# First score stacks formed by products on repeated weight columns, in a style-modulated attention kernel

### What is the reference?

```python
x0 = x
x = x * s1[:, None, :]
mu = jnp.mean(x, axis=-1, keepdims=True)
var = jnp.mean(jnp.square(x - mu), axis=-1, keepdims=True)
x = (x - mu) * jax.lax.rsqrt(var + 1e-5)
# dcoef(w, s) = rsqrt(einsum('oi,bi->bo', w**2, s**2) + 1e-8)
q = heads(jnp.einsum('bsh,oh->bso', x, q_weight) * q_dc[:, None, :])
k = heads(jnp.einsum('bsh,oh->bso', x, k_weight) * k_dc[:, None, :])
v_flat = jnp.einsum('bsh,oh->bso', x, v_weight) * v_dc[:, None, :] * s2[:, None, :]
attn = jax.nn.softmax(jnp.einsum('bhqd,bhkd->bhqk', q, k) * d ** -0.5, axis=-1)
out = jnp.einsum('bhqk,bhkd->bhqd', attn, heads(v_flat)).transpose(0, 2, 1, 3).reshape(B, S, H)
out = jnp.einsum('bsh,oh->bso', out, w_weight) * w_dc[:, None, :]
skip = jnp.einsum('bsh,oh->bso', v_flat, u_weight) * u_dc[:, None, :]
return x0 + out + skip
```

### What does the change do?

For pair 0, the weights of its two heads are written with every column three times, in stack order (`WTd`, and their squares, `WTsqd`, for the scale). A product on these columns gives the query or key in all three rows of its stack at once; `split_dup` then forms the high or low part of each row by a mask (`mark`) and writes the stack itself, without a transfer. This holds for the first 512 queries and for all keys of pair 0. The other 512 queries still go by transfer. The plain products of the first group come in `beside_first`, between pair 0's first scores, now in units of 256 columns; `BESIDE_BLOCKS` gives their number behind every two blocks. Four query units of the second group follow the first turn; its key units stand first in `rest`, and the units `wu` and `m` move behind the products of the last group. The pieces of the first group are stored in two parts: the 32 channels of pair 1, then, behind the load of pair 1's stacks, the 64 channels of pairs 2 and 3. GpSimd now takes the low parts of the first 512 queries and of the keys, in two halves of 512 columns. The second half of the tokens is turned by the ordinary units ("xt", 2) and ("xt", 3), emptied on ScalarE.

```diff
-FIRST_UNIT = 2
+FIRST_UNIT = 0
...
+        DW = HH * P
+        dup_full = early[:, 2048:2048 + 3 * 512].rearrange("p (u t) -> p u t", u=3)
+        dup_high = early[:, 3584:3584 + 3 * 512].rearrange("p (u t) -> p u t", u=3)
+        WTd = early[:, 5120:5120 + 2 * DW].rearrange("p (w a h) -> p w a h", w=2, a=HH)
+        WTsqd = early[:, 5120 + 2 * DW:5120 + 4 * DW].rearrange("p (w a h) -> p w a h", w=2, a=HH)
...
-        opening = [("wt", Q), ("wt", K), ("xt", 0), ("xt", 1), ("qk", 0, Q, 0), ("qk", 0, K, 0),
-                   ("wt", V), ("qk", 0, K, 1), ("qk", 0, Q, 1)]
-        FIRST_BESIDE = 0
-        beside_first = [("v", 0), ("v", 1), ("sums", V)] + [("v", t) for t in range(2, TB)]
-        beside_first += [("qk", 1, m, n) for m in (Q, K) for n in range(2 * C)]
+        opening = [("wt", Q), ("wt", K), ("xt", 0), ("xt", 1), ("sums", Q), ("dup", Q, 0), ("dup", K, 0),
+                   ("xt", 2), ("xt", 3), ("sums", K)]
+        DUPS = {("dup", Q, 0): 0, ("dup", K, 0): 1, ("dup", K, 1): 2}
+        BESIDE_BLOCKS = (1, 2, 2, 2, 2, 3, 2, 3, 2)
+        beside_first = [("dup", K, 1)] + [("qk", 0, Q, n) for n in (2, 3, 0, 1)] + [("qk", 0, K, n) for n in range(2 * C)]
+        beside_first += [("wt", V), ("sums", V)] + [("v", t) for t in range(TB)]
+        behind_first_turn = [("qk", 1, Q, n) for n in range(LEAD - 2)]
         TURN_AFTER = BLOCKS
 
-        rest = [unit for b in range(B) for unit in [("wu", i, b) for i in range(2)] + [("m", b, o) for o in range(HH)]]
+        rest = [("qk", 1, K, n) for n in range(2 * C)]
         rest += [("xt", t) for t in range(TB // 2, TB)] + [("qk", 2, m, n) for m in (Q, K) for n in range(2 * C)]
         rest += [("v", t) for t in range(TB, NT)] + [("qk", 3, m, n) for m in (Q, K) for n in range(2 * C)]
+        rest += [unit for b in range(B) for unit in [("wu", i, b) for i in range(2)] + [("m", b, o) for o in range(HH)]]
         rest += [("skip", t) for t in range(TB)] + [("att", t) for t in range(TB)]
 
         LAG = ALL - (BLOCKS + LEAD) // 2 + 1
         banked = opening + beside_first
         OPEN = len(banked)
-        banked.append(("turn", 0))
-        step_of = {unit: (FIRST_BESIDE + n - BLOCKS - LEAD) / 2 for n, unit in enumerate(beside_first)}
+        banked += [("turn", 0)] + behind_first_turn
+        step_of = {unit: (n - BLOCKS - LEAD) / 2 for n, unit in enumerate(beside_first + behind_first_turn)}
...
+            def store_pieces(g, m, first=0, last=P):
                 src, pieces = ((Q_PIECES, K_PIECES)[m]), (hi, lo)
-                sp.wait_ge(lo_ready, 4 + split_index(g, m) - 1 if g else 4)
+                sp.wait_ge(lo_ready, splits(g, m))
+                done = rest_stored[m] if g == 0 and first > 2 * D else stored[g][m]
                 for piece in (HI, LO):
                     to = [i for i, x in enumerate(src) if x == piece]
-                    sp.dma_start(piece_dram[m][g, :, to[0]:to[-1] + 1],
-                                 pieces[piece][:, m:m + 1].to_broadcast([P, len(to), S])).then_inc(stored[g][m], 16)
+                    sp.dma_start(piece_dram[m][g, first:last, to[0]:to[-1] + 1],
+                                 pieces[piece][first:last, m:m + 1].to_broadcast([last - first, len(to), S])).then_inc(done, 16)
...
-                    sp.wait_ge(stored[g][m], 32)
+                    sp.wait_ge(rest_stored[m] if p in range(2, PG) else stored[g][m], 32)
...
-            for m, c, split in ((Q, 0, 1), (K, 0, 2), (K, 1, 3), (Q, 1, 4)):
-                first_stack(0, m, c, split)
-            sp.wait_ge(first_loaded[Q][C - 1], 96)
+            first_stack(0)
             for m in (Q, K):
-                store_pieces(0, m)
+                store_pieces(0, m, 2 * D, 4 * D)
+            load_stacks(1)
+            for m in (Q, K):
+                store_pieces(0, m, 4 * D, P)
...
+            nc.gpsimd.memset(marks[:], 0.0).then_inc(pool_own, 1)
+            pool.wait_ge(pool_own, 4)
+            for i, (first, step, fill) in enumerate(((2, 3, 1.0), (0, 3, -1.0), (HEAD_ROWS, 1, 1.0))):
+                nc.gpsimd.affine_select(out=marks[:, i], in_=marks[:, i], compare_op=ALU.not_equal, fill=fill, base=-first,
+                                        pattern=[[-64, 2], [-step, D]], channel_multiplier=1).then_inc(marks_ready, 1)
+            nc.gpsimd.memset(early[:, 5120:5120 + 4 * DW], 0.0).then_inc(dup_cleared, 1)
...
             inverse_roots(0)
-            pool.wait_ge(sums_ready, 1)
-            demodulate(Q, 2, 0)
+            demodulate_first()
             inverse_roots(1)
-            demodulate(Q, 2, 1)
-            pool.wait_ge(lo_ready, 3)
-            pool.wait_ge(hi_ready, 4)
-            last_col = slice((C - 1) * 512, C * 512)
-            nc.gpsimd.tensor_tensor(lo[:, Q, last_col], lo[:, Q, last_col], hi[:, Q, last_col], ALU.subtract).then_inc(lo_ready, 1)
-            pool.wait_ge(lo_ready, 4)
+            demodulate_one(Q)
+            demodulate_one(K)
             for n in range(4):
                 style(n, W + n // B, n % B)
+            split_low(2, Q, slice(0, 512))
+            split_low(3, K, slice(0, 512))
+            split_low(4, K, slice(512, S))
...
+            def split_second_queries():
+
+                col = slice((C - 1) * 512, C * 512)
+                taken(dve, "qk", 0, Q, QK_UNITS - 1)
+                split_high(Q, col)
+                dve.wait_ge(hi_ready, 1)
+                nc.vector.tensor_tensor(lo[:, Q, col], lo[:, Q, col], hi[:, Q, col], ALU.subtract).then_inc(lo_ready, 1)
+
+            def split_dup(m, c):
+
+                u = DUPS["dup", m, c]
+                taken(dve, "dup", m, c)
+                nc.vector.tensor_scalar(dup_high[:, u].bitcast(I32), dup_full[:, u].bitcast(I32), 12, 12,
+                                        ALU.logical_shift_right, ALU.logical_shift_left).then_inc(dup_halved, 1)
+                dve.wait_ge(dup_halved, u + 1)
+                if m == K:
+                    dve.wait_ge(high_ones_ready, 1)
+                nc.vector.scalar_tensor_tensor((qst, kst)[m][:, 0, c * 512:(c + 1) * 512].bitcast(F32R), dup_full[:, u], mark[:, m:m + 1],
+                                               dup_high[:, u], ALU.mult, (ALU.subtract, ALU.add)[m]).then_inc(dup_split, 1)
...
+            events += [(block_step(3) + 0.1, "keys", None), (block_step(4) + 0.1, "queries", None)]
+            events += [(block_step(6) + 0.1, "first", (Q, 0)), (block_step(8) + 0.1, "first", (K, 0)),
+                       (block_step(10) + 0.1, "first", (K, 1))]
...
+                if unit in (("wt", Q), ("wt", K)):
+                    act.wait_ge(dup_cleared, 1)
+                    two_heads = [ps[:, bank, a * H:a * H + 2 * D].rearrange("p (n d) -> p n d", n=2).unsqueeze(3)
+                                 .to_broadcast([P, 2, D, 3]) for a in range(HH)]
+                    for a in range(HH):
+                        nc.scalar.activation(in_stack_order(WTsqd[:, unit[1]], a), two_heads[a], ACT.Square).then_inc(dup_squared, 1)
+                    for a in range(HH):
+                        nc.scalar.copy(in_stack_order(WTd[:, unit[1]], a), two_heads[a])
...
+                    act.wait_ge(dcoef_ready, m + 1)
                     if g and c == 0:
                         act.wait_ge(stored[g - 1][m], 32)
-                    if g == 1 and c == 0:
-                        for half in range(C):
-                            act.wait_ge(first_loaded[m][half], 96)
+                        if g == 1:
+                            act.wait_ge(rest_stored[m], 32)
+                    if (g, m, c) == (1, Q, 0):
+                        act.wait_ge(first_loaded, 96)
...
+                if kind == "dup":
+                    _, m, c = unit
+                    act.wait_ge(dup_demodulated, 2)
+                    if m == Q:
+                        last = nc.scalar.activation(dup_full[:, DUPS[unit]], ps[:, bank], ACT.Copy, scale=dcoef_dup[:, Q:Q + 1])
+                    else:
+                        last = nc.scalar.activation(dup_full[:, DUPS[unit]], ps[:, bank], ACT.Identity, bias=mark[:, 2:3],
+                                                    scale=dcoef_dup[:, K:K + 1])
...
+                if kind == "dup":
+                    _, m, c = unit
+                    taken(pe, "wt", m)
+                    taken(pe, "xt", 2 * c + 1)
+                    last = product(bank, [(WTd[:, m, a], xT[:, a, c * 512:(c + 1) * 512]) for a in range(HH)], 512)
...
-                if p == 0 and quarter == 0:
-                    pe.wait_ge(first_loaded[Q][half], 96)
-                    pe.wait_ge(first_loaded[K][kc], 96)
+                if p == 0 and quarter == 0 and half == 0:
+                    pe.wait_ge(dup_split, 2 + kc)
+                elif p == 0 and r == 8:
+                    pe.wait_ge(first_loaded, 96)
...
-                if q in (2, 3):
-                    pe.wait_ge(second_copied, q - 1)
...
-            sums_of_squares(Q, SUM_BANK, 0)
```

(160 more changed lines are left out.)

18 lines of the change are left out of this document (6 added, 12 removed).

### Where does the old version spend its time?

The page is one execution under the profiler, slowest core; times in us unless marked ns, Lnnn a source line. Parts: engine busy times, 40 slices in busy tenths (PEclk is TensorE's granted clock), DMA queues, the critical chain, the costliest instruction groups (busy, mean ns, idle before and its releaser), DMA issues.

```text
span 442.0 us, 10951 instructions
## 1 busy us (share of the span) xinstructions
PE 423.6 (96%) x4442; PEld 224.5 (51%) x4442; DVE 358.7 (81%) x632; ACT 321.4 (73%) x648; POOL 80.4 (18%) x73
## 2 busy tenths in 40 slices
PE   5999979999999999999999999999999999998986
PEld 4756655454545445444444444444444444444455
DVE  5656949998989899999999898989898989883023
ACT  1322505688888888888888888888888888868860
POOL 5409137760000002020000020212301113000000
PEclk9996968899999999999999999999999999979999
DMA  7321983330303045335312123148221412000013
GB/s 246 111 47 42 316 169 144 145 74 14 75 15 76 14 171 137 122 120 127 69 37 52 40 69 131 55 154 172 71 48 33 104 39 78 5 13 3 19 49 107
DMA packets 17592, 38.83 MB, mean 88 GB/s; under 512 B 4970, under 2 KB 8298, under 8 KB 17286
## 3 DMA queue, kind: packets, MB, share of 16 engines
q1 hardware_dynamic: 16326, 36.69, 28.9%
q10 hardware_dynamic: 1216, 1.44, 1.1%
HBM read 19.92 MB, written 14.93 MB: 79 GB/s over the span
## 4 chain that ended last, share of the span: by engine, by line
PE 83%; DMA 5%; DVE 5%; ACT 4%; issue 1%; SPq 1%; ACTq 0%
PE ps L950 27%; PE ps L920 19%; PE ps L900 15%; PE ps L814 10%; DVE mx L592 3%; PE ps L959 3%; PE ps L807 3%; ACT prob L744 3%; DMA k_pieces<-lo 2%; PE ps L824 2%; PE ps L778 2%; DMA Wr<-in_L_cond_q_weight_dram 2%; DMA kst<-k_pieces 1%; ACT WUT L724 1%; PE ps L893 1%
## 5 line engine op out<-in xcount | busy, mean ns | idle before, releaser
L592 DVE TENSOR_REDUCE mx<-ps 128x1 f32<-128x512 f32 x512 | 318.3, 683 | 41.1 <-PE ps L920 39.1
L744 ACT ACTIVATE prob<-ps 128x512 f32<-128x512 f32 x512 | 270.3, 603 | 49.4 <-PE ps L900 45.9
L920 PE MATMUL ps<-kst,qst 48*128 48x512 f32 x512 | 168.2, 451 | 4.3 <-DMA kst<-k_pieces 3.3
L900 PE MATMUL ps<-qst,kst 50*128 50x512 f32 x512 | 168.9, 445 | 1.6 <-ACT prob L744 1.0
L950 PE MATMUL ps<-prob,vv 128*32 128x256 f32 x2048 | 139.5, 391 | 2.1 <-ACT prob L744 2.1
L920 PEld LDWEIGHTS ps<-kst,qst 48*128 48x128 f32 x512 | 76.4, 190 | 60.1 <-DVE mx L592 33.7
L900 PEld LDWEIGHTS ps<-qst,kst 50*128 50x128 f32 x512 | 77.8, 187 | 36.2 <-ACT prob L744 27.7
L950 PEld LDWEIGHTS ps<-prob,vv 128*32 128x32 f32 x2048 | 54.3, 110 | 66.9 <-issue 38.1
L482 POOL TENSOR_TENSOR lo<-lo,hi 128x1024 f32<-128x1024 f32 x6 | 14.3, 2376 | 188.2 <-DVE hi L556 188.2
L714 ACT ACTIVATE lo<-ps,dcoef 128x256 f32<-128x256 f32 (+1 forms) x28 | 13.9, 504 | 16.9 <-PE ps L807 13.0
L495 POOL TENSOR_TENSOR X<-X,Wsc 128x256 f32<-128x256 f32 x16 | 11.7, 733 | 59.5 <-ACT Wsc L732 59.5
(11 more groups left out here) (76 smaller groups left out, 244.4 us busy)
## 6 DMA issues: line engine op xcount, KB each, us to landing
qst<-q_pieces SPq DMA_DIRECT2D x30, 192.0 KB, 3.9
kst<-k_pieces SPq DMA_DIRECT2D x30, 192.0 KB, 4.6
q_pieces<-hi SPq DMA_DIRECT2D x4, 1024.0 KB, 4.1
k_pieces<-hi SPq DMA_DIRECT2D x4, 1024.0 KB, 4.5
X<-in_x_dram SPq DMA_DIRECT2D x4, 512.0 KB, 8.5
q_pieces<-lo SPq DMA_DIRECT2D x4, 512.0 KB, 4.9
k_pieces<-lo SPq DMA_DIRECT2D x4, 512.0 KB, 5.4
X<-in_x_dram SPq DMA_DIRECT2D x2, 1024.0 KB, 6.0
```

The costliest lines, as they stand in the source:

```text
L592: nc.vector.tensor_reduce(mx[:, p % 2, 2 * r + hd:2 * r + hd + 1], ps[:, q % MAX_BANKS], AX.X, ALU.max).then_inc(chunk_taken, 1)
L744: last = nc.scalar.activation(prob[:, v % 4, c, hd], ps[:, bank], ACT.Exp, scale=SCALE)
L900: last = nc.tensor.matmul(ps[:, bank], kst[rows(hd, ROWS), p % SLOTS, s * P:(s + 1) * P].bitcast(F32R), qst[rows(hd, ROWS), p % SLOTS, c * ...
L920: nc.tensor.matmul(ps[:, q % MAX_BANKS], qst[rows(hd, HEAD_ROWS), p % SLOTS, qt * P:(qt + 1) * P].bitcast(F32R), kst[rows(hd, HEAD_ROWS), ...
```

### How long did it take before?

| what | value |
|---|---|
| median of 2 runs | 442.65 us (439.74 to 445.55) |
| the profiled execution's own time | 443.81 us |
| its span | 442.0 us |
| TensorE busy | 423.6 us (96%) |
| VectorE busy | 358.7 us (81%) |
| ScalarE busy | 321.4 us (73%) |
| GpSimd busy | 80.4 us (18%) |
| mean granted clock of TensorE | 0.969 |

### What did the forecast say?

TensorE was taken to set the pace from about 70 us. Line 900 starting 2 us earlier, perhaps 1 us lost in the long loop and 1 to 2 us of waits regained made about 3 us: 439.5 us, range 434 to 445.

### Faster or slower?

Change in run time: +1.7%.

| kernel | median | range | runs |
|---|---|---|---|
| before, on the same chip | 444.96 us | 439.4 to 446.05 | 10 |
| after | 451.26 us | 448.27 to 452.83 | 11 |

The ratio to the kernel before is 1.0172, with a 95% interval of 1.0124 to 1.0219. The change makes the kernel slower by about 7 us; the forecast was 3 us faster. The profiled execution after the change took 448.65 us, with a span of 446.8 us against 442.0 us.

A forecast was written before the change was run, and what follows sets the result against it.

The forecast's parts named there:

- the first maxima score: Pair 0's first score, ahead of the long loop: its operands were to need no transfer, letting it begin earlier.
- The earlier start: First maxima score of pair 0: estimated to start near 24 us, some 4.5 us earlier.
- The added work: TensorE between the first maxima score and line 900: net 6 us more products, four key units leaving already counted.
- The price of a unit: First group's plain products, 256 columns each: two units taken as 2.02 us, so eight units about 8 us.
- Pair 1's stacks: Stored alone and loaded sooner ahead of line 900: store and load mostly hidden, the 3.3 us wait gone.
- The long loop: Four key units of the second group return there, costing perhaps 1 us thanks to free slots and VectorE's pace.
- moving the products of W and U: WUT units moved apart from the first pairs: may give back 1 to 2 us of their waits.
- The way to the other side: Strongest slower case: late key split, stores and reload in series, long loop starting 5 us later, 448 us.

### Why was the prediction wrong?

**The main cause.** The changed kernel took 451.26 us, 1.0172 times the kernel before (1.0124 to 1.0219). It is slower because TensorE waits 4.83 us, from about 37 to 41.9 us, for the second 512 queries of pair 0's second head, and then runs at a low clock. Their transfer was issued at 37.1 us, behind the emptying of a key product in ScalarE's program, though the data were ready at 32.1 us. With that issue moved ahead of the emptying of four products, and nothing else, the kernel took 443.47 us, 0.9999 times the kernel before (0.9951 to 1.0047), and the start of the scores of the third kind (the transposed scores with the maxima taken off, which open the long loop) moved from 73.3 us to 65.4 us. Within that interval the whole slowdown goes with this one wait and the slower products behind it; by the medians of that chip 0.4% remain (443.47 us against 441.54 us).

**The step that failed.** The prediction said of the first maxima score that its operands no longer go through a transfer, and it summed the stretch up to the first score of the third kind without any remaining wait: 6 us more products against 4.5 us of earlier start and 3.3 us of a removed wait. For eight of pair 0's sixteen blocks no transfer is left. From the ninth on, the scores need the other 512 queries, which still go by transfer, and half of them from ScalarE's queue. In the kernel before, that half was issued at 39.70 us and TensorE began the ninth block at 43.50 us, without a wait. After the change TensorE reaches the ninth block at 37.0 us, 6.5 us earlier, but the issue comes only 2.6 us earlier, and the transfer, now beside a store, lands at 41.83 us. The prediction had no term for it. Measured, it is 4.83 us of wait, and in the profiled execution 1.9 us of slower products behind it.

**The earlier start: right, and too small.** Forecast near 24 us; measured 22.70 us against 28.57 us.

**The added work: near the forecast, in part by luck.** The prediction let the scores of the third kind begin 2 us earlier, at 68 us. With the transfer issued early they begin at 65.35 us against 69.75 us of before, 4.4 us earlier; as changed, at 73.33 us. From the first score to there the forecast was 2.7 us more than before, 6 us of work less the removed 3.3 us; with the early transfer it is 43.0 us against 41.2 us, 1.8 us more. But this stretch now holds three waits that the prediction did not have, of 1.7, 1.3 and 0.5 us, and its granted clock is 0.92 against 0.83 of before, which works the other way. The price of a unit was misread: the four instructions of 2.02 us are one unit, not two, and ran while the clock was low (0.63 from 36 to 42 us). At a clock of 1.00 eight instructions, two units, take 1.99 us, so the price holds all the same.

**Pair 1's stacks: right.** The wait of 3.3 us on their load is gone, and no wait on a load of stacks took its place.

**The long loop: 2 to 3 us off in sum.** The four key units that returned to it were put at 1 us, and moving the products of W and U was to give back 1 to 2 us. From the first score of the third kind to the second turn, where two of the key units stand, the loop takes 20.2 us after and 19.4 us before; from the second to the fifteenth turn it takes 292.8 us after and 291.6 us before. That is 2.0 us more, where 0 to 1 us less was forecast; how it divides between the two terms was not run apart. The moved products give no sign of a gain: of the intervals between turns, the two that hold most of them take 23.1 and 23.2 us after (250.78 to 273.86 to 297.01 us), against 22.8 and 22.9 us before (89.13 to 111.97 to 134.83 us). There was less to win than forecast, as TensorE's waits on them were 0.6 us before; after, they are 1.2 us (before first, then after; total us, times, longest us):

```profile
PE ps L824 <- ACT WUT L724: 0.6, 2, 0.3
```

```profile
PE ps L965 <- ACT WUT L792: 0.6, 2, 0.3
PE ps L886 <- ACT WUT L792: 0.6, 2, 0.3
```

**The way to the other side: a near time, another mechanism.** As the strongest way to a slower kernel the prediction named a late split of the keys, with the stores and loads behind it holding back the long loop, and 448 us. In the chain of waits these do carry 50 to 73 us. But with the maxima sent ahead of the last four of those loads, 4.4 us earlier, the kernel took 449.55 us and the third kind of scores moved by 0.95 us only: TensorE was busy until then with products and with the fillers (products whose results nothing uses, which stand behind the first turn before and after the change).

**What stays open.** With the early issue the profiled execution is 3.0 us shorter than that of before (439.0 us against 442.0 us), while the ratio of the timed runs shows no difference within 0.5%. Executions of the kernel before spread from 436.3 to 446.2 us, so a gain of 1 to 2 us can't be told from none. How much of the 4.83 us is the late issue and how much the store of query pieces beside it (3.5 us to landing against 2.0 us for the same size) was read from the trace and not run apart. How much the low clock behind the wait costs on average is open too: the traces show 1.9 us with a wait of 4.83 us, and none with a wait of 4.1 us in the kernel whose fillers were left out.

### What carries over to other kernels?

An engine that both empties products and issues transfers issues them in its program's order: here ScalarE's queue issued at 37.1 us what was ready at 32.1 us. When products move, look at what stands behind them in that program: for each transfer, compare the time its data are ready with the time its queue issues it, and with the time of its first reader. A sum of work and removed waits is not enough for a stretch whose order has changed; each remaining wait on a transfer needs its own line, and so does the slower clock that can follow an idle stretch of TensorE (here up to 1.9 us). A long chain through a transfer queue is no proof that the queue sets the time, if other work would end only just before it.

### What did the runs show of the hardware that was not expected?

The clock's answer to the wait was larger than expected: at 42 to 48 us the granted clock was 0.54 behind 4.83 us without products, and the stretch up to the first turn took 1.9 us longer than in the kernel without this wait, 40% on top of the wait itself. It varies from one execution to the next. At 30 to 40 us the clock was 0.83 with the maxima moved alone and 1.00 in the kernel that also left out the later fillers, whose program is the same up to there; behind its wait of 4.1 us that execution had 0.83 from 42 to 48 us, and took no longer to the first turn than the kernel without the wait. At 380 to 390 us it was 1.00 in the first of these two and 0.77 in the second.

The clock was also low where TensorE had hardly waited. In the kernel before it was 0.63 from 36 to 42 us, with TensorE busy for all six, and for 5.80 us of the six ahead of them (window, its length, TensorE's busy time and instructions, those of the other engines; the third number from the end is the granted clock):

```profile
30.00:36.00 6.00, 5.80 (x22) 3.94 (x20) 5.34 (x10) 0.91 (x3) 2.19 (x2) 0.80 0.16 34
36.00:42.00 6.00, 6.00 (x20) 3.62 (x19) 3.05 (x5) 1.12 (x3) 6.00 (x5) 0.63 0.12 27
```
